# Tail of the self-attention ordered by groups, and the last expert's rows placed by a product

**Trace summary.** How to read it: one execution, slowest core, us unless ns; L and a number is a source line. 1 busy time by engine, 2 the same in 40 slices (tenths; PEclk the granted TensorE clock), 3 DMA queues, 4 the chain that set the end, 5 groups by cost and what they waited for, 6 DMA issues and landing times.

```text
span 865.9 us, 13872 instructions
## 1 busy us (share of the span) xinstructions
PE 790.6 (91%) x5418; PEld 640.8 (74%) x5418; DVE 580.8 (67%) x1099; ACT 386.8 (45%) x723; POOL 282.5 (33%) x245
## 2 busy tenths in 40 slices
PE   7997657898899999978899999997899999999998
PEld 5554446745688888866798989876575698998988
DVE  6449998499688888835465556548874575849381
ACT  2335453223477777733555554743534521304040
POOL 4003920023611211125465555670515033333200
PEclk8999868899999999998999999999999999999999
DMA  8932000490679999717133333200003111100001
GB/s 339 419 159 75 1 1 1 177 405 19 225 288 321 330 343 333 262 24 287 73 123 122 122 122 122 99 0 6 24 2 146 49 49 50 48 12 40 1 1 49
DMA packets 23586, 114.09 MB, mean 132 GB/s; under 512 B 2497, under 2 KB 9953, under 8 KB 11745
## 3 DMA queue, kind: packets, MB, share of 16 engines
q1 hardware_dynamic: 20450, 109.02, 33.2%
q0 software_dynamic: 3072, 4.20, 2.4%
HBM read 107.97 MB, written 5.24 MB: 131 GB/s over the span
## 4 chain that ended last, share of the span: by engine, by line
PE 75%; DVE 16%; ACT 4%; issue 3%; DMA 2%; SPq 0%; DVEq 0%; ACTq 0%
PE psum L135 38%; PE psum L1758 6%; PE psum L1460 3%; PE psum L1794 2%; DVE arena L1164 2%; PE psum L1733 2%; DVE f_hT_hi L2274 2%; PE psum L1804 2%; PE psum L2141 2%; PE psum L719 2%; PE psum L1770 2%; PE psum L1445 2%; DVE arena L1587 1%; DVE arena L1588 1%; PE psum L1409 1%
## 5 line engine op out<-in xcount | busy, mean ns | idle before, releaser
L1560 DVE TENSOR_TENSOR we_lo<-arena,we_hi 128x1024 fp32r<-128x1024 f32 x80 | 96.1, 1219 | 21.5 <-ACT we_hi L1511 21.5
L2235 ACT ACTIVATE arena<-psum,bcol 128x512 f32<-128x512 f32 x64 | 44.0, 690 | 114.4 <-PE psum L135 88.3
L1511 ACT ACTIVATE we_hi<-arena 128x1024 fp32r<-128x1024 f32 x80 | 80.7, 1055 | 0.0
L135 PE MATMUL psum<-f_w_lo,f_hT_hi 128*128 128x256 f32 x256 | 72.4, 283 | 0.0
L135 PE MATMUL psum<-f_w_hi,f_hT_hi 128*128 128x256 f32 x256 | 72.4, 283 | 0.0
L135 PE MATMUL psum<-f_w_hi,f_hT_lo 128*128 128x256 f32 x256 | 72.3, 283 | 0.0
L1685 POOL DMA_INDIRECT acc_rows<-w_even,arena x16 | 26.4, 1649 | 124.4 <-DMA acc_rows<-w_even,arena 99.0
L1758 PE MATMUL psum<-arena 128*128 128x257 f32 x256 | 62.4, 387 | 1.0 <-DVE arena L1977 0.9
L2126 POOL CAST f_w_hi<-arena 128x2048 fp32r<-128x2048 f32 x8 | 16.0, 1998 | 138.1 <-PE psum L135 60.1
L2276 DVE TENSOR_TENSOR f_hT_lo<-arena,f_hT_hi 128x512 fp32r<-128x512 f32 x64 | 57.2, 894 | 2.2
L135 PE MATMUL psum<-we_hi,c_xgT_hi 128*128 128x512 f32 x128 | 53.0, 414 | 3.4 <-DVE c_xgT_lo L1614 3.4
(11 more groups left out here) (301 smaller groups left out, 2142.0 us busy)
## 6 DMA issues: line engine op xcount, KB each, us to landing
arena<-in_ctxT SPq DMA_DIRECT2D x16, 1028.0 KB, 9.1
arena<-in_ctx SPq DMA_DIRECT2D x16, 1024.0 KB
arena<-in_we_g SPq DMA_DIRECT2D x16, 1024.0 KB, 8.5
arena<-in_we_u SPq DMA_DIRECT2D x16, 1024.0 KB, 11.0
arena<-in_we_d SPq DMA_DIRECT2D x16, 1024.0 KB, 6.3
arena<-in_f_w SPq DMA_DIRECT2D x8, 1024.0 KB, 4.8
arena<-in_ctx_last SPq DMA_DIRECT2D x8, 512.0 KB
w_odd<-in_w SPq DMA_DIRECT2D x1, 2048.0 KB, 21.3
```

Of the source, the lines that this page charges most:

```text
L135: r = pe.matmul(o, lhsT[i][at_l], rhs[j][at_r], start=(start and n == 0), stop=(stop and n == 2))
L1511: act.activation(we_part(we_hi[e % 2], i), we_part(we[e % 3], i), ACT.Copy).then_inc(c_whi, 1)
L1560: dve.tensor_tensor(we_part(we_lo[e % 3], i), we_part(we[e % 3], i), we_part(we_hi[e % 2], i).bitcast(F32), ALU.subtract).then_inc(c_wlo, 1)
L2235: act.activation(f_tmp[c % 2], bank[c % 4][:, :], ACT.Gelu, bias=bcol[:, K_BE1 + e * 8 + m:K_BE1 + e * 8 + m + 1]).then_inc(f_gel, 1)
```

**Old kernel.**

| | us |
|---|---|
| median of 3 runs | 871.11 (867.48 to 871.63) |
| the profiled execution's time | 867.89 |
| its span | 865.9 |
| PE busy | 790.6 (91%) |
| DVE busy | 580.8 (67%) |
| ACT busy | 386.8 (45%) |
| GpSimd busy | 282.5 (33%) |

**Computes.**

```python
def _layernorm(x, axis=-1, eps=1e-05):
    m = jnp.mean(x, axis=axis, keepdims=True)
    v = jnp.var(x, axis=axis, keepdims=True)
    return (x - m) / jnp.sqrt(v + eps)
...
    def _L0_attn_ref(x, w_attn, b_attn, w_proj, b_proj):
        ...
        att = sparsemax_lastdim(att)
        y = jnp.einsum('bhqk,bhkd->bhqd', att, v)
        y = y.transpose(0, 2, 1, 3).reshape(B, T, C)
        return y @ w_proj + b_proj
...
    def _L0_ffn_ref(hidden_states, gate_w, Wg, Wu, Wd, Sg, Su, Sd):
        ...
        logits = flat_x @ gate_w.T
        scores = jax.nn.softmax(logits, axis=-1).T
        topk_weight, topk_idx = jax.lax.top_k(scores, C)
        xg = flat_x[topk_idx]
        g = jnp.einsum('ecd,eid->eci', xg, Wg)
        u = jnp.einsum('ecd,eid->eci', xg, Wu)
        h = jax.nn.gelu(g, approximate=False) * u
        eo = jnp.einsum('eci,edi->ecd', h, Wd)
        eo = eo * topk_weight[..., None]
        flat_out = jnp.zeros_like(flat_x).at[topk_idx.reshape(-1)].add(eo.reshape(-1, d))
        out = flat_out.reshape(b, s, d)
        sg = hidden_states @ Sg.T
        su = hidden_states @ Su.T
        shared = jax.nn.gelu(sg, approximate=False) * su @ Sd.T
        return out + shared
...
    x = x + _L0_xattn_ref(_layernorm(x, axis=-1), ctx_1024, L0_xattn_W, L0_xattn_b)
    x = x + _L0_attn_ref(_layernorm(x, axis=-1), L0_attn_w_attn, L0_attn_b_attn, L0_attn_w_proj, L0_attn_b_proj)
    x = x + _L0_ffn_ref(_layernorm(x, axis=-1), L0_ffn_gate_w, L0_ffn_Wg, L0_ffn_Wu, L0_ffn_Wd, L0_ffn_Sg, L0_ffn_Su, L0_ffn_Sd)
    x = x + _L1_xattn_ref(_layernorm(x, axis=-1), ctx_1024, L1_xattn_Wq, L1_xattn_Wk, L1_xattn_Wv, L1_xattn_Wo, L1_xattn_bo)
    ...
```

**Patch.** In stage b the last four groups are ordered by hand on PE, ACT and DVE, with three products that keep PE at work in between. The layernorm of the first half runs before the last two projections; the second half is done in pairs of groups, and the router's logits are formed as soon as a group is turned. In stage c only 15 experts' rows go through the indirect DMA; the table is loaded to `z` after the 15th. The rows of the 16th are placed by eight products with 0/1 matrices that VectorE makes from the row numbers; the sum of product and table goes to `x`. In stage d the first queries wait for the even pair of groups alone, and the second half's scaling into `z` moves behind the first head keys, in another form of instruction; GpSimd waits for the first half's scaling alone.

```diff
-        WARM_TURN, WARM_SORTED, WARM_ADDED, WARM_LN, WARM_START = 6, 14, 10, 8, 14
-        LN_BANKS = ((0, 1, 2, 3), (0, 1, 6, 7), (4, 5, 6, 7), (0, 1, 2, 3), (6, 7, 4, 5), (4, 5, 6, 7))
+        WARM_TURN, WARM_SORTED, WARM_TURNED, WARM_ADDED, WARM_LN, WARM_START = 6, 14, 3, 6, 8, 14
+        LN_BANKS = ((0, 1, 2, 3), (0, 1, 6, 7), (7, 3, 4, 5), (0, 1, 2, 3), (6, 7, 4, 5), (4, 5, 6, 7))
...
+        def dve_variances_pair(dve, j):
+
+            for g in (2 * j, 2 * j + 1):
+                i = dve.bn_aggr(mv[:, g, :], stats[:, g, :])
+            link(dve, i)
+            gs = slice(2 * j, 2 * j + 2)
+            dve.tensor_scalar(veps[:, gs], mv[:, gs, 1], EPS, None, ALU.add).then_inc(ln_var, 1)
+
+        def dve_scale_pair(dve, j):
+
+            dve.wait_ge(ln_std, 4 + j)
+            gs = slice(2 * j, 2 * j + 2)
+            link(dve, dve.reciprocal(rstd[:, gs], std[:, gs]))
+            for g in (2 * j, 2 * j + 1):
+                dve.tensor_scalar(z[:, g, :], x[:, g, :], mv[:, g, 0:1], rstd[:, g:g + 1],
+                                  ALU.subtract, ALU.mult).then_inc(ln_z, 1)
+
+        def act_std_pair(act, j):
+
+            act.wait_ge(ln_var, 4 + j)
+            gs = slice(2 * j, 2 * j + 2)
+            act.activation(std[:, gs], veps[:, gs], ACT.Sqrt).then_inc(ln_std, 1)
...
-            attend(4, G)
+            turn(4)
+            turn(5)
+            pe_keep_warm(pe, WARM_TURNED, 7)
+            values(4)
+            turn(6)
+            values(5)
+            project(4)
+            turn(7)
+            values(6)
+            project(5)
+            pe_turn_z(pe, 2, 0)
+            values(7)
+            project(6)
+            pe.wait_ge(ln_zT_odd, 5)
+            project(7)
+
+        def pe_router_c(pe):
+
+            def logits(gs):
+                for g in gs:
+                    for k in range(DT):
+                        i = pe.matmul(bank[7][:, g * E0:g * E0 + E0], zT[:, k, g * P:g * P + P], c_gate[:, k, :],
+                                      start=(k == 0), stop=(k == DT - 1))
+                return i
+
+            wait_weights(pe, 2)
+            pe_turn_z(pe, 2, 1, (0,))
+            pe_wait_zT(pe, 2, 0)
+            logits(range(4))
+            pe.wait_ge(ln_zT_even, 6)
+            logits((4, 5))
+            pe_turn_z(pe, 2, 1, (1,))
+            pe.wait_ge(ln_zT_odd, 6)
+            logits((6, 7)).then_inc(r_logit, 1)
...
-                for g in range(4 * half, 4 * half + 4):
-                    act.wait_ge(q["lowered"], g + 1)
-                    act.activation(S[:, g, :], S[:, g, :], ACT.Relu).then_inc(q["probs"], 1)
-            act_attend(act, 1, 4, G)
+                if half == 0:
+                    for g in range(4):
+                        clip(g)
+            clip(4)
+            clip(5)
+            act_turned(act, 1, 4)
+            clip(6)
+            act_turned(act, 1, 5)
+            clip(7)
+            act_values_out(act, 1, 4)
+            act_turned(act, 1, 6)
+            act_std(act, 2, 0)
+            act_values_out(act, 1, 5)
+            act_turned(act, 1, 7)
+            act_values_out(act, 1, 6)
+            act_zT(act, 2, 0)
+            act_values_out(act, 1, 7)
+            act_std_pair(act, 2)
+            act_zT(act, 2, 1)
+            act_std_pair(act, 3)
...
-            for g in range(G):
-                dve_residual(dve, 1, g)
+
+            def added(g):
+
+                dve.wait_ge(q["out"], g + 1)
+                dve.tensor_tensor(x[:, g, :], bank[g % 4][:, 0:D], x[:, g, :], ALU.add).then_inc(q["added"], 1)
+                dve.wait_ge(q["added"], g + 1)
+                return dve_stats(dve, g)
+
+            for g in range(4):
+                i = added(g)
+            link(dve, i)
+            dve_variances(dve, 0)
+            dve_scale(dve, 2, 0)
+            for j in (2, 3):
+                for g in (2 * j, 2 * j + 1):
+                    i = added(g)
+                link(dve, i)
+                if j == 3:
+                    dve.memset(tick[:, :], 0.0).then_inc(x_done, 1)
+                dve_variances_pair(dve, j)
+                if j == 2:
+                    dve_zT(dve, 2, 0)
+                dve_scale_pair(dve, j)
+            dve_zT(dve, 2, 1)
...
+        c_last = small[:, 16:17]
+        c_place = zT_flat[:, 0:T].rearrange("p (g t) -> p g t", g=G)
+        c_placed = [bank[g][:, 0:D] for g in range(4)] + [bank[4 + g // 2][:, g % 2 * D:g % 2 * D + D] for g in range(4)]
...
-            sp.wait_ge(c_added, 16 * E0)
+            sp.wait_ge(c_added, 16 * (E0 - 1))
             for half in range(2):
                 gs = slice(4 * half, 4 * half + 4)
-                sp.dma_start(x[:, gs, :], acc_dram.rearrange("(g p) d -> p g d", p=P)[:, gs, :]).then_inc(loaded_x[half], 16)
+                sp.dma_start(z[:, gs, :], acc_dram.rearrange("(g p) d -> p g d", p=P)[:, gs, :]).then_inc(loaded_x[half], 16)
...
+            pe.wait_ge(c_pick, 3)
+            pe.wait_ge(c_eo_out, E0)
+            for g in range(G):
+                pe.matmul(c_placed[g], c_place[:, g, :], c_eo[(E0 - 1) % 2], start=True, stop=True).then_inc(c_sy, 1)
...
+            def places():
+
+                dve.wait_ge(c_xt, E0)
+                for g in range(G):
+                    i = dve.tensor_scalar(c_place[:, g, :], const[:, C_IOTA:C_IOTA + P], float(P * g), c_last,
+                                          ALU.add, ALU.is_equal)
+                i.then_inc(c_pick, 1)
+
+            def placed(g):
+
+                dve.wait_ge(c_sy, G + max(g, g // 4 * (g | 1)) + 1)
+                dve.tensor_tensor(x[:, g, :], c_placed[g], z[:, g, :], ALU.add).then_inc(c_sx, 1)
...
+                if e == E0 - 1:
+                    places()
...
-            dve.wait_ge(loaded_x[0], 32)
-            dve.memset(tick[:, :], 0.0).then_inc(x_done, 1)
-            dve_layernorm_loaded(dve, 3, 32)
+            for half in range(2):
+                dve.wait_ge(loaded_x[half], 32)
+                for g in range(4 * half, 4 * half + 4):
+                    placed(g)
+                    if g == 0:
+                        dve.memset(tick[:, :], 0.0).then_inc(x_done, 1)
+                    if g % 4:
+                        dve.wait_ge(c_sx, G + g)
+                        dve_stats(dve, g - 1)
+                dve.wait_ge(c_sx, G + 4 * half + 4)
+                link(dve, dve_stats(dve, 4 * half + 3))
+                dve_variances(dve, half)
+                if half == 0:
+                    dve_scale(dve, 3, 0)
+            dve_zT(dve, 3, 0)
...
-            for e in range(E0):
+            for e in range(E0 - 1):
...
-            pe_wait_zT(pe, 3, 0)
+            pe.wait_ge(ln_zT_even, 7)
             for j in range(2):
                 queries(0, j, bank[PRO_Q[j]])
+            pe.wait_ge(ln_zT_odd, 7)
...
+            act_std(act, 3, 1)
...
+            dve.wait_ge(ln_std, ln_mark(3, 1))
+            link(dve, dve.reciprocal(rstd[:, 4:G], std[:, 4:G]))
+            for g in range(4, G):
+                dve.scalar_tensor_tensor(out=z[:, g, :], in0=x[:, g, :], scalar=mv[:, g, 0:1],
+                                         in1=rstd[:, g:g + 1].broadcast_to([P, D]),
+                                         op0=ALU.subtract, op1=ALU.mult).then_inc(ln_z, 1)
...
-            pool.wait_ge(ln_z, 4 * G)
+            pool.wait_ge(ln_z, 3 * G + 4)
...
-                    pe.wait_ge(c_added, 16 * E0)
-                    pe_keep_warm(pe, WARM_ADDED, 1)
-                if k in (1, 2, 4):
+                    pe_keep_warm(pe, WARM_ADDED, 7)
+                if k in (2, 4):
```

More of the change, by code:

```diff
@@ L53 @@
 EPS = 1e-5
-C_ID, C_CAUSAL, C_HEAD, C_BATCH, C_INV, C_COS, C_SIN, C_TRI, C_END = np.cumsum(
-    [0, P, L, HB, BG, L, L, L, E1 * E1]).tolist()
+C_ID, C_CAUSAL, C_HEAD, C_BATCH, C_INV, C_COS, C_SIN, C_TRI, C_IOTA, C_END = np.cumsum(
+    [0, P, L, HB, BG, L, L, L, E1 * E1, P]).tolist()
 K_B, K_BQ, K_BK, K_RB1, K_BE1, K_END = np.cumsum([0, DT, DT, DT, RH // P, E1 * I1 // P]).tolist()
@@ L176, in dve_stats, with ln_mark @@
             return dve.bn_stats(stats[:, g, :], x[:, g, :])
+        def ln_mark(k, half):
+            return 2 * k + half + 1 + (k > 2)
         def dve_variances(dve, half):
@@ L188, in dve_scale @@
             gs = slice(4 * half, 4 * half + 4)
-            dve.wait_ge(ln_std, 2 * k + half + 1)
+            dve.wait_ge(ln_std, ln_mark(k, half))
             link(dve, dve.reciprocal(rstd[:, gs], std[:, gs]))
@@ L252, in act_std @@
         def act_std(act, k, half):
-            act.wait_ge(ln_var, 2 * k + half + 1)
+            act.wait_ge(ln_var, ln_mark(k, half))
             gs = slice(4 * half, 4 * half + 4)
@@ L264, in act_layernorm, with pe_turn_z @@
             for half in range(2):
-                act_std(act, k, half)
+                if (k, half) != (3, 1):
+                    act_std(act, k, half)
                 if (k, half) != (3, 1):
                     act_zT(act, k, half)
-        def pe_turn_z(pe, k, half):
```

(26 more changed lines are left out.)

**Forecast.** PE has most of the chain that ended last and waits at two seams for short dependent steps on other engines. Gains of 4.5 to 5 and 4 to 5 us, together about 9.5, take 871.1 to 861.5 us, range 855 to 867.

**After the run.** The edit saved 0.81% of the run time.

| | before | after | ratio, 95% interval |
|---|---|---|---|
| median, 7 runs each | 870.61 us (867.48 to 871.63) | 864.99 us (861.68 to 865.71) | 0.9919 (0.9898 to 0.994) |
| the same two kernels on another chip, 11 and 6 runs | 871.38 us (868.88 to 875.02) | 863.15 us (862.06 to 864.95) | 0.9901 (0.9874 to 0.9927) |
| profiled execution | 867.89 us | 861.68 us | |
| its span | 865.9 us | 859.7 us | |

The kernel is faster by 0.6 to 1.3%, taking the two intervals together. Executions of one kernel lie up to 6 us apart, so what follows is read from the places of events in the traces, and the times only confirm it. The trace of the changed kernel is that of its fastest execution: three of the seven took 861.7 to 862.0 us, and four 865.0 to 865.7, of which the trace says nothing.

What follows compares the result with a forecast made beforehand.

Steps and rivals of the forecast that it cites:

- first seam: Last projection to router's logits: about 6 us instead of 12.7, projection 1 to 2 us later, net gain 4.5 to 5 us.
- second seam: Last experts to stage d's first queries: the 16th add and its landing leave the path, net gain 4 to 5 us.
- the quarter of 5.51 us: First seam: only a quarter of the 5.51 us of logits stays behind the last projection.
- head of the second seam: Table load starts near 382.5 instead of 387.74, 4 us left at the scaling, queries start near 392 instead of 398.17.
- the second half's scaling gives 1 to 2 us back: Second seam, stage d: the second half's scaling, now behind the head keys, costs 1 to 2 us of the gain.
- the way in which the change would gain nothing: Clock falls in PE's longer gaps, late scaling holds up stage d's first softmax by 3 us: time about 871.

**Why the prediction was right, and which of its terms was wrong.**

The forecast was 861.5 us (range 855 to 867), a gain of about 9.5 us in two seams: the first from the end of self-attention to the router's logits, the second from the last experts to the first queries and softmax of stage d. Measured were 864.99 us, 5.6 us less than before, and 8.2 us less in a second set of runs on another chip. Direction and range held: the first seam came out about as priced and gave most of the gain by itself. The second seam's size did not hold.

**The first seam was sized well, and it is the main cause of the measured gain.** Forecast: about 6 us between the last projection and the end of the router's logits instead of 12.7, with the projection 1 to 2 us later, net 4.5 to 5 (the terms as given make 4.7 to 5.7). In the trace it is 5.7 us, the projection ends 1.6 us later, and the logits end 5.4 us earlier (169.7 to 164.3). These 5.4 us are still there, to a tenth, when the last expert's rows are multiplied by the router's weights (383.2 to 377.9), and the span in the end is 6.2 us shorter. With the first seam alone changed the kernel took 867.97 us beside 871.8 us before on the same chip, 3.8 us less by these medians and 5.0 us (2.9 to 7.2) by the ratio of the runs, 0.9943. Of the 32 logit products, which ran in 5.51 us at a granted clock of 0.65 before, 24 moved out of the path and ran at 1.00. The last eight, the only ones behind everything, took 1.39 us at 0.71, which is the quarter of 5.51 us that the forecast had put in.

**The head of the second seam was sized well.** Forecast: load of the table near 382.5 instead of 387.7 without the first seam's shift, 4 us won at the scaling, 6 at the queries. Less the 5.4 us of the first seam the trace has 5.2 at the load, 3.8 at the scaling and 5.6 at the queries. The first queries also kept their clock, 1.00 instead of 0.70, and took 3.69 us instead of 5.23, so that the first scores came 6.7 us earlier by this seam alone.

**The step that failed: "the second half's scaling gives 1 to 2 us back".** In the traces of before and after it took back, with what it drew after it, 5.7 us of the 6.7. It was priced by rows in which GpSimd is idle beside the scaling (four in 1.38 us). At its new place it took 4.42 us, 0.83 to 1.48 each, and it stands in front of the first softmax's maximum, which came 4.3 us behind the start of the scores instead of 1.1. The reason is an engine that the forecast left out. GpSimd used to wait for this scaling; since the change it waits for the first half's only, starts at 386.5 instead of 399.7, and is in the middle of its context rows when the scaling comes. The timeline of the changed kernel, VectorE's scalings in overlapping stretches (a row of two runs from the first one's start to the second one's end), then GpSimd:

```profile
395.90 0.86 DVE L2176 SCALAR_TENSOR_TENSOR z<-x,mv,rstd 128x256 f32<-128x256 f32 x1
...
395.90 2.27 DVE L2176 SCALAR_TENSOR_TENSOR z<-x,mv,rstd 128x256 f32<-128x256 f32 x2
...
396.69 2.23 DVE L2176 SCALAR_TENSOR_TENSOR z<-x,mv,rstd 128x256 f32<-128x256 f32 x2
...
398.10 2.23 DVE L2176 SCALAR_TENSOR_TENSOR z<-x,mv,rstd 128x256 f32<-128x256 f32 x2
...
395.22 1.26 POOL L2225 TENSOR_TENSOR d_n_lo<-arena,d_n_hi 128x512 fp32r<-128x512 f32 x1
396.44 1.45 POOL L2218 TENSOR_TENSOR arena<-arena 128x512 f32<-128x512 f32 x1
397.95 0.69 POOL L2223 CAST d_n_hi<-arena 128x512 fp32r<-128x512 f32 x1
398.72 1.32 POOL L2225 TENSOR_TENSOR d_n_lo<-arena,d_n_hi 128x512 fp32r<-128x512 f32 x1
```

The four scalings end at 396.76, 398.17, 398.92 and 400.33. The four GpSimd instructions end at 396.48, 397.89, 398.64 and 400.04. Each scaling ends 0.28 or 0.29 us behind one GpSimd instruction. These ends read as taking turns: a scaling waits until the GpSimd instruction has ended, and the next GpSimd instruction is under way before the next scaling gets its turn. That GpSimd is the cause was shown by holding GpSimd back alone: with its second batch of rows begun only behind the scaling, the same four instructions took 1.67 us and the kernel 858.58 us, beside 863.15 us for the change on the same chip. The second seam was then 6.8 us shorter than before (26.4 us instead of 33.2, from the weighing of the last expert's rows to the end of the second queries), more than the 4 to 5 us that were forecast for it.

The Trainium skill's page "SBUF — State Buffer", section "Who interferes with whom", says that a VectorE instruction with two inputs from SBUF and a GpSimd instruction that reads SBUF contend for shared ports, that these are an exclusive lock, and that the order of issue decides who blocks. The ends above agree with it. The Trainium skill's same section also lets the form with one tensor use the shared ports in some modes; in this case that form, put back at the late place, was held as well, 4.04 us for four, so this other form was no way out.

**What that wait drew after it.** With the scaling late, PE, which turns the scaled groups for the queries of the second quarter, stood mostly idle from 398.3 to 403.4 (1.28 us of work in 5.05), and these second queries ran at a granted clock of 0.56: 6.59 us instead of 3.73. With eight products of no use put into that gap and the slow scaling left, they took 3.73 us at a clock of 1.00, so these 2.9 us are the clock's. The forecast named this as the way in which the change would gain nothing, a lower clock in PE's longer gaps and a late scaling that holds up the softmax by 3 us, but gave it no part in the likeliest case. In the second seam it happened at nearly that size, while the first queries and the head keys kept a clock of 1.00: of the second seam's 6.7 us, 2.8 were lost by the start of the second queries and 2.9 in them, and 1.0 were left in the pair of traces.

**What stays open.** What the second seam is worth in the mean. By the traces of before and after it is 1 us. Against the kernel with the first seam alone (ratio 0.9943), in whose trace the second queries met the lower clock in part (5.42 us), the change's ratios of 0.9919 and 0.9901 make it 2 to 4 us, but the intervals overlap and the runs are from different chips. How often the kernel before meets the lower clock there can't be told from one trace. Nor is it known why the kernel with the old form of scaling at the late place had a median of 861.17 us: its trace shows only 0.1 to 0.3 us less in this seam than the change's, but it is the trace of the slowest of four executions.

**What to carry to other kernels.**

When a change lets an engine start earlier, look at what that engine will be doing at the time when the moved steps run: a step that was priced while a neighbour was idle has another price beside it, and an edge that seems to be only a delay (GpSimd waiting for the scaling) can be what keeps two engines out of each other's way. When a chain is shortened in front of PE, look for the next gap of PE behind it; a wait there is paid twice if the clock falls in it. And price a gain from the traces when executions of one kernel differ by half a per cent, from the length of a stretch between two events rather than from a place: the same experts took 213.4 us in one trace and 215.0 in another.

**What the runs showed of the hardware.**

Beside GpSimd at work an elementwise VectorE instruction of 128x256 fp32 from SBUF to SBUF took 0.83 to 1.48 us with two tensors and 0.75 to 1.42 us with one; alone 0.48 and 0.41 us. GpSimd gave way too, but less: its subtraction of 128x512 took 1.44 to 1.46 us beside the form with two tensors and 1.26 to 1.32 us else. A gap of PE of 5.05 us with 1.28 us of work in it was followed by queries at a granted clock of 0.56, and one of 2.87 us with 1.04 us of work, in the kernel in which GpSimd stood back, by queries at 1.00. The length of the gap is not all: one of 2.71 us with 0.87 us of work was followed by 1.00 in the kernel before, and one of 2.74 us with 0.90 us of work by 0.69 in the kernel with the first seam alone.
